# Edge sets moved out of the last group and the layer borders, and the maps' sum moved from GpSimd to VectorE

## What was changed

The last group of the last layer and the two borders hold no edge sets any more; layer 2 (counted from 0) has 7 and four times 12 sets, layer 3 has 7 and three times 10. A down product of two tiles is split in `part` and `down`, and a slot may stand between them. Within the first turns `soften` and `turn_q` of group 3 (and, in the last layer, of group 4) move to a later turn. VectorE computes `AGG` plus `X` in place of GpSimd, ahead of each `stat_f`; `stat_f` of piece 3 moves from the slice block to the last turn, the sum, moments and scales of the last piece come as three steps among the tiles of the slice block, and there `norm_f` comes after the next tile's logits. Registrations of the new steps are left out of the diff.

```diff
...
@@ -244,22 +243,30 @@
         [("soften", 0, 1)] if l == 0 else []) + [("calc_c", l, 1)] + normed_c(l, 0) + [("bias", l, 0)]
+def downs(l, g, h, n, *between):
+
+    if pairs(HALF[h][1])[n][1] == 1:
+        return [("down", l, g, h, n)]
+    return [("part", l, g, h, n)] + list(between) + [("down", l, g, h, n)]
+
+
 def first_turn(l):
-    s = ups(l, 0, 0, 0, 1) + normed_c(l, 1) + [("bias", l, 1)]
     if l == 0:
+        s = ups(l, 0, 0, 0, 1) + normed_c(l, 1) + [("bias", l, 1)]
         s += turned_q(0, 1)[:1] + queries(0, 2) + softened(0, 2) + ups(l, 0, 0, 1, 2) + turned_q(0, 1)[1:2]
         s += ups(l, 0, 0, 2, 3) + turned_q(0, 1)[2:] + queries(0, 3) + softened(0, 3)
         s += woven(ups(l, 0, 0, 3) + ups(l, 0, 1, 0, 2), turned_q(0, 2))
         s += queries(0, 4) + softened(0, 4) + woven(ups(l, 0, 1, 2), turned_q(0, 3))
         s += [("load_q", 1), ("load_k", 1)]
     else:
-        s += slotted(ups(l, 0, 0, 1), 0, 5, 3) + [("soften", l, 3)] + ups(l, 0, 1, 0, 1) + turned_q(l, 3)[:1] + ups(l, 0, 1, 1, 2)
-        s += [("slot", 1)] + turned_q(l, 3)[1:2] + ups(l, 0, 1, 2, 3) + turned_q(l, 3)[2:] + [("slot", 7)] + ups(l, 0, 1, 3)
-        s += [("soften", l, 4)]
-    s += slotted(attended(l, 2), None, None, None, None, None, 8) + [("calc_c", l, 2), ("down", l, 0, 0, 0)] + turned_q(l, 4)[:2]
-    s += [("slot", 2), ("down", l, 0, 0, 1)] + turned_q(l, 4)[2:] + [("sum", l, 0, 0), ("slot", 6)] + normed_c(l, 2)[:2]
-    s += [("down", l, 0, 1, 0)] + normed_c(l, 2)[2:] + [("bias", l, 2), ("sum", l, 0, 1), ("slot", 4)]
+        late = l == LAYERS - 1
+        s = ups(l, 0, 0, 0, 2) + normed_c(l, 1) + [("bias", l, 1)] + slotted(ups(l, 0, 0, 2), 5, 0)
+        s += [] if late else [("soften", l, 4)]
+        s += slotted(ups(l, 0, 1, 0, 2), None, 1) + ([] if late else turned_q(l, 4)[:1]) + slotted(ups(l, 0, 1, 2), None, 2)
+    s += attended(l, 2) + [("calc_c", l, 2)] + downs(l, 0, 0, 0, ("slot", 6)) + (turned_q(l, 4)[:2] if l == 0 else [] if late else turned_q(l, 4)[1:2])
+    s += [("down", l, 0, 0, 1)] + ([] if l and late else turned_q(l, 4)[2:]) + [("sum", l, 0, 0), ("slot", 3)] + normed_c(l, 2)[:2]
+    s += downs(l, 0, 1, 0, ("slot", 7)) + normed_c(l, 2)[2:] + [("bias", l, 2), ("sum", l, 0, 1), ("slot", 4)]
     return s
@@ -269,19 +276,21 @@
     a = g - 1
     s = []
     if more:
-        s += [("calc_a", n, a)] + slotted(ups(l, g, 0, 0, 3), None, 9, 4)
+        s += [("calc_a", n, a)] + slotted(ups(l, g, 0, 0, 3), None, 13, 4)
         na = normed_a(n, a)
         s += na[:1] + ups(l, g, 0, 3) + [("slot", 0)] + na[1:2] + ups(l, g, 1, 0, 1) + [("slot", 8)] + na[2:] + ups(l, g, 1, 1, 2)
-        s += [("slot", 1), ("keys", n, a), ("slot", 5)]
+        s += ([("soften", l, 3)] if l and g == 1 else []) + [("slot", 1), ("keys", n, a), ("slot", 5)]
         if not last:
             s += queries(n, a) + [("slot", 2)]
         s += slotted(ups(l, g, 1, 2), 10, 6) + [("kmax", n, a), ("kexp", n, a)]
+        s += turned_q(l, 3) if l and g == 1 else []
         if not last:
             s += [("qexp", n, a)]
     else:
         if last:
             return last_turn(l, g)
-        s += slotted(ups(l, g, 0), 0, 5, 3, 8) + slotted(ups(l, g, 1), 1, 6, 4, 9)
+        s += slotted(ups(l, g, 0), 8, 5, 9, 0) + ([("soften", l, g + 2)] if g < 3 else [])
+        s += slotted(ups(l, g, 1), 10, 1, None, 6) + (turned_q(l, g + 2) if g < 3 else [])
     if not last:
         s += attended(l, g + 2)
         if more:
@@ -289,7 +298,7 @@
         s += [("calc_c", l, g + 2)]
     elif more:
         s += [("load_1", n)]
-    s += [("down", l, g, 0, 0)]
+    s += downs(l, g, 0, 0, *([] if more else [("slot", 4)]))
     if more and not last:
         s += turned_q(n, a)[:1]
     s += [("down", l, g, 0, 1)]
@@ -306,9 +315,9 @@
         if not last:
             s += [("slot", 3)] + turned_q(n, a)[2:]
     if not last:
-        s += normed_c(l, g + 2)[:2] + [("down", l, g, 1, 0)] + normed_c(l, g + 2)[2:] + [("bias", l, g + 2)]
+        s += normed_c(l, g + 2)[:2] + downs(l, g, 1, 0, ("slot", 9 if more else 3)) + normed_c(l, g + 2)[2:] + [("bias", l, g + 2)]
     else:
-        s += (normed_a(n, NG - 1) if more else []) + [("down", l, g, 1, 0)]
+        s += (normed_a(n, NG - 1) if more else []) + downs(l, g, 1, 0)
     s += [("sum", l, g, 1)]
     if not last:
         s += [("slot", 11 if more else 7)]
@@ -344,12 +353,10 @@
 def last_turn(l, g):
-    s = ups(l, g, 0, 0, 1) + [("slot", 0)] + ups(l, g, 0, 1, 2) + [("slot", 1)] + ups(l, g, 0, 2, 3) + [("slot", 2)]
-    s += [("xsum", 0), ("stat_f", 0)] + rows_f(0) + ups(l, g, 0, 3) + [("xsum", 1), ("stat_f", 1)] + rows_f(1)
-    s += ups(l, g, 1, 0, 2) + normed_f(0) + ups(l, g, 1, 2) + [("xsum", 2), ("xsum", 3)]
-    s += [("down", l, g, 0, 0)] + normed_f(1)[:1] + [("down", l, g, 0, 1), ("sum", l, g, 0)] + sliced(0) + normed_f(1)[1:2]
-    s += sliced(1) + [("soft", 0), ("stat_f", 2), ("down", l, g, 1, 0), ("sum", l, g, 1), ("xsum", 4)] + normed_f(1)[2:]
-    return s
+    s = [("stat_f", 0)] + rows_f(0) + ups(l, g, 0) + [("stat_f", 1)] + rows_f(1) + ups(l, g, 1, 0, 2) + normed_f(0)
+    s += ups(l, g, 1, 2) + [("load_e",), ("stat_f", 2)] + downs(l, g, 0, 0) + normed_f(1)[:1] + [("down", l, g, 0, 1), ("sum", l, g, 0)]
+    s += sliced(0) + normed_f(1)[1:2] + sliced(1) + [("soft", 0), ("stat_f", 3)] + normed_f(1)[2:] + downs(l, g, 1, 0)
+    return s + [("sum", l, g, 1), ("blank",)]
 EARLY_TURNS = 17
@@ -358,20 +365,22 @@
 def slices():
-    s = []
+    s, rows = [], []
     for t in range(NT):
         s += [("logit", t + 2)] if t + 2 < NT else []
+        s += rows
         if t == NT - 1:
             s += [("norms",)]
         s += [("token", t)]
         s += sliced(t + 2)[1:] if t + 2 < NT else []
         s += [("soft", t + 1)] if t + 1 < NT else []
         s += [("ssum", t)] if 0 < t < NT - 1 else []
-        s += {0: [("stat_f", 3)], 2: [("stat_f", 4)]}.get(t, [])
+        s += {3: [("xsum", NG - 1)], 4: [("moments_f", NG - 1)], 6: [("scales_f", NG - 1)]}.get(t, [])
+        rows = []
         if t + 2 * G < NT:
             s += [("row_f", t + 2 * G)]
             i, g = t % G, t // G + 2
-            s += [("norm_f", g, i // 2)] if i % 2 or i == G - 1 else []
+            rows = [("norm_f", g, i // 2)] if i % 2 or i == G - 1 else []
         s += [("sturn", t - 1)] if 1 <= t <= EARLY_TURNS else []
     return s
@@ -392,9 +401,8 @@
 FIRST_SET = (1, 3)
-TURN_SETS = {(1, 3): 3, (1, 4): 8, **dict(zip([(2, g) for g in range(NG)], (10, 10, 9, 9, 9))),
-             **dict(zip([(3, g) for g in range(NG)], (10, 10, 10, 9, 3)))}
-HEAD_SETS = {2: 2, 3: 2}
+TURN_SETS = {(1, 3): 3, (1, 4): 9, (2, 0): 7, **{(2, g): 12 for g in range(1, NG)}, (3, 0): 7, **{(3, g): 10 for g in range(1, NG - 1)}}
+HEAD_SETS = {}
 assert (sum(TURN_SETS.values()) + sum(HEAD_SETS.values())) * HU == NCH
@@ -752,10 +760,9 @@
                 sp.wait_ge(sem["ms_done"], LAYERS)
                 sp.dma_start(BOE[:, :], b_out.broadcast_to([128, D])).then_inc(sem["fold_in"], 16)
-            def xsum(g):
-                if g == 0:
-                    sp.wait_ge(sem["wide_ready"], until("wide_ready", "up", LAYERS - 1, NG - 1, 1, UPS - 1))
-                    sp.dma_start(WFX, w_fx).then_inc(sem["f_in"], 16)
+            def load_e():
+                sp.wait_ge(sem["wide_ready"], until("wide_ready", "up", LAYERS - 1, NG - 1, 1, UPS - 1))
+                sp.dma_start(WFX, w_fx).then_inc(sem["f_in"], 16)
             def store():
                 for first, tiles in STORES:
...
@@ -860,18 +867,14 @@
                                         bass.IndirectOffsetOnAxis(ap=REC3[:, n, 0:1].bitcast(I32), axis=0)).then_inc(sem[f"msgs{h}"], 16)
-            def xsum(g):
-                pool.wait_ge(sem["agg_done"], NCH)
-                pool.wait_ge(sem["row_done"], until("row_done", "sum", LAYERS - 1, g, 1))
-                x_ = X[:, g * G:(g + 1) * G, :]
-                pool.tensor_tensor(x_, x_, AGG[:, g * G:(g + 1) * G, :], ALU.add).then_inc(sem["x_summed"], 1)
-                if g == NG - 1:
-                    pool.memset(EB, 0.0).then_inc(sem["e_blank"], 1)
-                    pool.memset(DIAG, 0.0).then_inc(sem["e_blank"], 1)
-                    pool.wait_ge(sem["e_blank"], 2)
-                    for i in range(2):
-                        pool.memset(DIAG[FG * i:FG * (i + 1), FG * i:FG * (i + 1)], 1.0).then_inc(sem["e_blank"], 1)
-                        pool.wait_ge(sem["e_blank"], 3 + i)
+            def blank():
+                pool.wait_ge(sem["row_done"], until("row_done", "sum", LAYERS - 1, NG - 1, 1))
+                pool.memset(EB, 0.0).then_inc(sem["e_blank"], 1)
+                pool.memset(DIAG, 0.0).then_inc(sem["e_blank"], 1)
+                pool.wait_ge(sem["e_blank"], 2)
+                for i in range(2):
+                    pool.memset(DIAG[FG * i:FG * (i + 1), FG * i:FG * (i + 1)], 1.0).then_inc(sem["e_blank"], 1)
+                    pool.wait_ge(sem["e_blank"], 3 + i)
             def ssum(t):
```

(58 more changed lines are left out.)

## What the kernel has to compute

```python
def reference(x, src, dst, edge_weight, ...):
    xn = layernorm(x)
    x = x + gnn(xn) + mixer(xn)
    return x + slices(layernorm(x))

def gnn(xn):            # messages over edges
    msgs = (xn @ W)[dst] * edge_weight[:, None]
    return segment_sum(msgs, src, num_segments=3125)

def mixer(x):           # four layers
    for i in range(4):
        h = layernorm(x) * ln1_g[i] + ln1_b[i]
        x = x + linear_attention(h, Wq[i], Wk[i], Wv[i], Wo[i]) + bo[i]
        h = layernorm(x) * ln2_g[i] + ln2_b[i]
        x = x + gelu(h @ W1[i] + b1[i]) @ W2[i] + b2[i]
    return x

def slices(x):
    fx, xm = heads(x @ W_fx + b_fx), heads(x @ W_x + b_x)
    s = softmax((xm @ W_slice + b_slice) / clip(temperature, 0.1, 5.0))
    tok = (s.T @ fx) / (s.sum(rows) + 1e-5)
    mixed = attention(tok @ W_q, tok @ W_k, tok @ W_v)
    return (s @ mixed) @ W_out + b_out
```

## The kernel as it stood

| | |
|---|---|
| Median of three runs | 1794.83 us (1790.9 to 1802.5) |
| Profiled execution, its own time | 1795.47 us, span 1793.2 us |
| TensorE busy | 1573.6 us (88%) |
| VectorE busy | 1035.1 us (58%) |
| GpSimd busy | 877.0 us (49%) |
| ScalarE busy | 607.4 us (34%) |
| Mean granted TensorE clock | 0.973 of full speed |

### Profiler output for the unedited kernel

One profiled execution on the slowest core, in us unless ns is written; L12 is line 12 of the kernel. 1 busy time (PEld: TensorE's weight loads), 2 busy tenths in 40 slices (PEclk: granted clock), 3 DMA queues, 4 the chain that ended last, 5 costly groups with the idle time before them and its releaser, 6 DMA issues.

```text
span 1793.2 us, 21860 instructions
## 1 busy us (share of the span) xinstructions
PE 1573.6 (88%) x6849; PEld 1208.5 (67%) x6849; DVE 1035.1 (58%) x2969; ACT 607.4 (34%) x1523; POOL 877.0 (49%) x897
## 2 busy tenths in 40 slices
PE   2787899999889999987899999988698888977898
PEld 1565677877767778775768777766486676653457
DVE  4986544452554365557667667645676465565551
ACT  5562534344234333322132333222211112235740
POOL 4207777777777762422564525450556356322210
PEclk9898999999999999999999999999899999988999
DMA  5101000000100011221222212131223123300002
GB/s 181 36 29 31 14 3 3 2 3 25 53 4 3 3 38 42 60 90 55 75 83 62 74 39 83 54 100 51 77 73 93 50 80 95 36 12 1 1 1 72
DMA packets 50258, 84.50 MB, mean 47 GB/s; under 512 B 21069, under 2 KB 34528, under 8 KB 49121
## 3 DMA queue, kind: packets, MB, share of 16 engines
q0 software_dynamic: 32656, 56.25, 11.4%
q1 hardware_dynamic: 17488, 26.86, 4.7%
HBM read 74.99 MB, written 8.07 MB: 46 GB/s over the span
## 4 chain that ended last, share of the span: by engine, by line
PE 43%; DVE 12%; issue 5%; POOL 2%; ACT 1%; DVEq 1%; DMA 0%; ACTq 0%; POOLq 0%
PE P L1069 12%; PE P L1082 8%; PE P L1053 6%; DVE AGG L1610 4%; PE P L933 3%; PE P L1222 2%; PE P L1134 2%; PE P L989 2%; PE P L906 2%; PE P L959 2%; DVE HOT L1583 1%; PE P L1144 1%; DVEq L1610 1%; DVE ST L1411 1%; POOL MSG L859 1%
## 5 line engine op out<-in xcount | busy, mean ns | idle before, releaser
L859 POOL DMA_INDIRECT MSG<-support_rows,REC x416 | 402.1, 967 | 492.3 <-PE P L1082 368.5
L842 POOL DMA_INDIRECT edge_records<-REC x392 | 388.5, 991 | 123.3 <-issue 123.0
L1053 PE MATMUL P<-big,W 128*128 128x250 f32 (+1 forms) x1280 | 369.4, 435 | 14.0 <-ACT UT L1347 7.7
L1069 PE MATMUL P<-W,UT 128*125 128x256 f32 x1600 | 355.0, 380 | 0.4
L1069 PEld LDWEIGHTS P<-W,UT 128*125 128x125 f32 x1600 | 296.8, 188 | 47.8 <-issue 5.0
L1053 PEld LDWEIGHTS P<-big,W 128*128 128x128 f32 x1280 | 239.9, 193 | 104.8 <-issue 13.3
L1610 DVE TENSOR_TENSOR AGG<-P,AGG 125x256 f32 x416 | 176.4, 424 | 192.5 <-PE P L1082 173.9
L1347 ACT ACTIVATE UT<-P,COLS 128x375 f32<-128x375 f32 (+1 forms) x320 | 165.5, 521 | 315.1 <-PE P L1053 314.8
L1082 PE MATMUL P<-MSG,HOT 128*125 128x256 f32 x832 | 208.3, 394 | 54.9 <-issue 22.3
L1082 PEld LDWEIGHTS P<-MSG,HOT 128*125 128x125 f32 x832 | 155.7, 193 | 101.5 <-DVE HOT L1583 47.1
L1239 ACT ACTIVATE big<-P,COLS 128x250 f32<-128x250 f32 (+1 forms) x240 | 110.2, 523 | 264.3 <-PE P L906 264.1
(11 more groups left out here) (236 smaller groups left out, 1827.1 us busy)
## 6 DMA issues: line engine op xcount, KB each, us to landing
W<-in_w SPq DMA_DIRECT2D x8, 1024.0 KB, 5.4
MSG<-support_rows,REC POOLq DMA_INDIRECT x416, 2.8
edge_records<-REC POOLq DMA_INDIRECT x392
AGG<-in_x SPq DMA_DIRECT2D x5, 625.0 KB
support_rows<-MSG SPq DMA_DIRECT2D x5, 625.0 KB
out<-X SPq DMA_DIRECT2D x6, 500.0 KB
WQK<-in_w_qk SPq DMA_DIRECT2D x8, 256.0 KB
WVO<-in_w_vo SPq DMA_DIRECT2D x4, 512.0 KB, 3.7
```

The costliest lines, as they stand in the source:

```text
L842: pool.indirect_dma_start(rec_d, bass.IndirectOffsetOnAxis(ap=REC0[:, e, 3:4].bitcast(I32), axis=0), REC0[:, e, :], None).then_inc(sent[i] ...
L859: pool.indirect_dma_start(MSG[:, n % UNIT, :], None, sup_d, bass.IndirectOffsetOnAxis(ap=REC3[:, n, 0:1].bitcast(I32), axis=0)).then_inc(s ...
L1053: mm = pe.matmul(WIDE[n % 2][:, 0:tiles * T], W1[:, k, j * 128:(j + 1) * 128], KX[g % 2][:, k, off * T:(off + tiles) * T], start=(k == 0), ...
L1069: mm = pe.matmul(row_bank(r)[0:T, i * D:(i + 1) * D], UT[h][:, j, at], W2[:, j, :], start=(j == 0), stop=(j == FB - 1))
```

## Measured

Change in run time: -2.7%.

The kernel after takes 1747.24 us (median of four runs, 1739.4 to 1750.5), against 1792.87 us for the kernel before on the same chip: ratio 0.9729, 95% interval 0.9679 to 0.9779, so 45.6 us less. The profiled execution has a span of 1743.1 us against 1793.2.

A forecast was written before the change was run, and what follows sets the result against it. TensorE was taken to bound the kernel (88% of the span), so only its idle time or lower clock could be regained: 10 + 10 + 8 + 7 - 6 = 29 us off 1794.8 gives 1766 us, range 1750 to 1783.

The forecast's parts named there:

- of the 39 us that the edge products wait ... I take 7 off: In the layers, edge products wait 39 us for their matrices and issue; closer to GpSimd's pace, 7 us should go.
- The borders lose four sets that filled bubbles, and layer 2 packs 12 sets in a turn: 6 us back.: Cost at the layer borders and in layer 2: uncovered bubbles and denser sets give back 6 us of the gain.
- The two 4.1 us waits for the softened queries should go, 8 us.: In the layers, TensorE's two 4.1 us waits for a first turn's softened queries should vanish, gaining 8 us.
- The end, 10 us: Last group's end: without sets there, VectorE sums and takes statistics beside TensorE's up products; 10 us of 10.4 idle gained.
- The slice block, 10 us: Slice block's start: moving one statistic and splitting another between softmax steps gains 10 of 10.7 us idle plus about 4 clock.
- The strongest way to the other side: VectorE's sums and four statistics make it the last turn's wait, keeping only 10 us; borders and denser sets cost 15: 1800 us.

## Looking back

### Why the prediction was wrong

The prediction was 1766 us, a gain of 29; the kernel took 1747.2 us, 45.6 less than before. Direction and bound were right: TensorE does the same work and idles 44 us less. The main cause of the outcome is that TensorE no longer comes too early for things that other engines deliver at their own pace: message sets in layer 3 (a set is four gathers issued by GpSimd and TensorE's edge products on them), and normalised rows from VectorE in the slice block. With the sets of layer 3's turns put back at their old places TensorE's idle time rose by 19.4 us and the kernel took 1762.2 us (ratio to before 0.980, against 0.973 for the whole change); with the turning of the rows put back into the old tile it rose by 13.0 us and the kernel took 1759.7 (ratio 0.978). The prediction gave the first 7 us and did not speak of the second.

- **The step that failed most: "of the 39 us that the edge products wait ... I take 7 off".** All waits of the edge products after 690 us fell by 22 us, from 54.7 to 32.6, and in layer 3 from 29.2 to 4.7. The prediction knew the price of a gather, but set 3.9 us (four times 967 ns) for a set where the trace has 1.25 us from one gather to the next, 5.0 us a set; and it did not compare that with the distance between two sets, some 3.65 us of TensorE's work where one quarter of the up products on two tiles stood between them. From these two numbers follow the waits of 1.3 to 1.4 us at the last sets of a run, while GpSimd then stood still for 10.7 us through the down products. That the waits are for the gathers was shown on the kernel before: with one gather in four left out and nothing moved, the waits that the trace put down to VectorE's `HOT` in layer 3 fell from 15.0 to 1.5 us, and it took 1752.7 us, ratio 0.9745.
- **"The borders lose four sets that filled bubbles, and layer 2 packs 12 sets in a turn: 6 us back."** This was about nothing. At the border to layer 3 the waits between the attention products and the first turn were 8.6 us before (1.5, 3.5, 1.6 and 2.0 in the timeline) and are 6.5 after (1.5, 3.35, 1.6): the sets had not filled that bubble, one of them waited 3.5 us in it. In layers 1 and 2, with seven more sets, the sets' waits rose from 25.5 to 27.9 us. This is read from the two traces; neither the border sets nor the counts of layer 2 were put back alone.
- **"The two 4.1 us waits for the softened queries should go, 8 us."** They went, but in layers 1 and 2 the turns of those queries now stand behind the keys' exponentials, and TensorE waits there for ScalarE's copy: 5.4 us in layer 2 and 3.3 in layer 1. Only in layer 3 did nothing take the place of the 4.1 us; over all layers this term was near zero. This too is read from the traces and was not put back alone.
- **The end, 10 us: size right, 13 measured, reason half right.** The waits of the last group of layer 3, 13.5 us from 1540 to 1580 us before, fell to 0.3. The prediction's account (sums late because the sets end late, then slow on GpSimd) holds, but either half of the change would have done: with three sets put back into the last group and VectorE summing, 1.9 us of idle time came back (ratio 0.971); with GpSimd summing and no sets there, 2.4 (ratio 0.972), and neither time can be told from that of the whole change (0.973). Two readings were off without harm: the two slow operations of VectorE stood beside GpSimd's third and fourth sums and not its second and third, and the 600 ns from which 1.5 us a sum was estimated is a mean over two widths (689 and 423 ns); VectorE's sum took 1.48 us.
- **The slice block, 10 us: size right by luck, 13.4 measured, reason wrong.** The prediction gave the gain to the statistics that leave VectorE's softmax chain. With both statistics put back the idle time rose by 1.1 us only. What removed it is a line that the prediction did not speak of: `norm_f`, TensorE's turn of the rows, one tile later, behind the next logits, so that a row that is late by a statistic is still early enough. With that line put back and the statistics left at their new places, the idle time was 21.1 us, against 20.3 before and 8.1 after. Of the 13.4 us, 12.3 are idle time; the 4 us that the prediction saw lost to the clock hardly came back, as the busy time fell by 1.1.
- **The strongest way to the other side**, 1800 us with VectorE as the new wait of the last turn, did not come: VectorE with the sums and four statistics in the last turn had the first rows ready before TensorE asked for them.

The idle time by the traces: about 15 us less from the sets' waits in layer 3's second to fourth turn (19.4 before, 4.7 after; putting the places back cost 4 us more than that), 13 in the last group, 12 in the slice block, some 9 from layer 3's border and first turn, less 5 in layers 1 and 2. Of the 9, the trace has 2 at the border, 4.1 at the queries and 3.2 at the first turn's sets; how they divide between fewer sets, their places and the moved queries was not tried.

### What to carry to other kernels

Where an engine feeds another through a double buffer, compare the feeder's time for one delivery with the time between two uses, stretch by stretch. Here a delivery took 5.0 us and the uses came 3.65 us apart: once what stood in the buffer was used up, each use waited 1.3 to 1.4 us, though the feeder stood still for 10.7 us soon after. Spreading the same uses into the stretch where the feeder stood still took these waits away. Let a consumer in a loop take its operand one iteration later where order allows it; here that took away 13 us of waits for a producer that is late now and then, with the producer left as it was. Before giving a gain to the largest item on the chain, look for the quiet line of the diff that moves the consumer.

### What the hardware showed

Beside GpSimd's sums of 125 x 1280, a VectorE shift of 125 x 5 whole numbers took 2.81 us in place of 0.17, and the multiply-add behind it as long, in the kernel before and again with the sums put back; each ended within 0.1 us of the end of one of GpSimd's sums (2.88 us each), as did the short addition ahead of them (0.59 in place of 0.17), while VectorE's statistics over five tiles kept their 1.73 us. The Trainium skill's page "SBUF — State Buffer" (section "SBUF: two separate sides") says that the port pair that the two engines share is an exclusive lock which one of them holds for a whole instruction; these rows agree for the three short operations.

The engine that a wait is put down to can be a bystander: the sets' waits were named after VectorE's last `HOT`, which ended about 0.5 us before the product, and they left with the gathers, VectorE's work being the same. TensorE's products of the slice block, the same 427 or 428 of them, took 121.3 us in the execution with the sets' places put back, at a granted clock of 1.00, and 125.9 us after, at 0.96; a difference of a few us between two kernels' times can come from that alone.
